# Value product in one piece per pair, and new engine orders in two attention phases

### What is the reference?

```python
# second phase: 8 heads of 64, 5 experts, 2 selected
wv = _topk_mask(gl_v, SEL) * jax.nn.sigmoid(gl_v)
xv = jnp.einsum('btd,edk->btek', x, Wv)
v = jnp.einsum('bthe,btek->bhtk', wv, xv)
probs = jax.nn.softmax(jnp.einsum('bhid,bhjd->bhij', q * scale, k), axis=-1)
attn = jnp.einsum('bhij,bhjd->bihd', probs, v)
out = jnp.einsum('bthe,bthk,ekd->btd', mask_o, attn, Wo)

# third phase: 16 heads, 3-dimensional queries and keys, values of 8
scores = jnp.einsum('bhtd,bhsd->bhts', q3, k3) * scale + q_on_dir[..., :, None] * k_on_dir[..., None, :]
scores = jnp.where(causal, scores, -jnp.inf)
attn = jax.nn.softmax(scores, axis=-1)
out = jnp.einsum('bhts,bhsd->bhtd', attn, v)
return out.transpose(0, 2, 1, 3).reshape(b, t, c) @ wo
```

### What was edited?

In the third phase the two halves of a pair's value product (`meet(p, 0)`, `meet(p, 1)`) stand side by side on TensorE; fills, scores and small products are dealt anew around them, with different orders for even and odd pairs. The small products get other slots (`plan`), and ScalarE, VectorE and GpSimd take their work in an order that matches. In the second phase some small products and VectorE pieces get other slots, and ScalarE makes one exponential earlier, ahead of the copy of the attention. Nothing is computed differently.

```diff
-    USES = {0: "xnT", 1: "v0", 2: "back2", 4: "v1", 5: "v2", 6: "v3", 7: "q0", 9: "k1", 10: "q1", 11: "q2", 13:
-            "back3", 16: "k0", 18: "y0", 19: "y1", 20: "y2", 21: "out", 22: "back0", 24: "back1", 29: "q3", 30:
-            "k3", 31: "k2"}
-    PIECES = {1: ["stats"], 2: ["prodA2", "prodB2"], 4: ["first_sum2", "xn"], 6: ["take_v0", "beats", "count1",
-              "count2"], 8: ["count3", "count4", "take_v1"], 10: ["pick"], 11: ["second_sum2"], 13: ["prodA3",
-              "prodB3", "first_sum3"], 16: ["second_sum3"], 18: ["weights0"], 19: ["weights1"], 23: ["add_out",
-              "prodA0", "prodB0"], 25: ["second_sum0", "prodA1"], 26: ["prodB1"], 27: ["weights2"], 28:
-              ["first_sum1"], 29: ["weights3"], 31: ["second_sum1"]}
+    USES = {0: "xnT", 1: "v0", 2: "back2", 4: "v1", 5: "v2", 6: "v3", 7: "q0", 10: "k1", 11: "q1", 12: "q2", 13:
+            "back3", 16: "k0", 17: "y0", 18: "y1", 19: "y2", 20: "out", 22: "back0", 26: "back1", 29: "q3", 30:
+            "k2", 31: "k3"}
+    PIECES = {2: ["prodA2", "prodB2", "stats"], 3: ["first_sum2"], 4: ["xn"], 6: ["take_v0", "beats", "count1",
+              "count2"], 8: ["count3", "count4", "take_v1"], 9: ["pick", "second_sum2"], 13: ["prodA3", "prodB3",
+              "first_sum3"], 14: ["second_sum3"], 18: ["weights0", "weights1"], 23: ["add_out", "prodA0",
+              "prodB0"], 25: ["second_sum0"], 26: ["prodA1"], 27: ["prodB1", "weights2"], 28: ["first_sum1"], 31:
+              ["second_sum1", "weights3"]}
...
                         exp_ahead(i + 1, 0)
+                        exp_ahead(i + 1, 1)
                         if i == T - 2 and not (kind == "first" and p == 0):
                             pair_att(g - 1, (p - 1) % PAIRS, read_by(b, p, kind))
-                        exp_ahead(i + 1, 1)
+                        small(2 * i + 3)
                         move(i + 1, 0)
-                        small(2 * i + 3)
                         move(i + 1, 1)
...
         if 0 <= n < B:
-            put(0, 1, "c1")
+            put(0, 0, "c1")
             put(4, 0, "back0")
             put(6, 1, "back1")
         if 1 <= n <= B:
             put(1, 0, "back2")
             put(3, 0, "back3")
             put(3, 1, "turn")
-            put(5, 1, "out")
+            put(6, 0, "out")
         if n + 1 < B:
-            put(4, 1, "c0")
+            put(5, 0, "c0")
         if n + 2 < B:
-            put(1, 1, "proj")
+            put(2, 0, "proj")
             put(2, 1, "v")
...
# GpSimd
-                    if p == 0 and 0 <= kind < B:
+                    if p == 1 and 0 <= kind < B:
                         c_parts(n, 1, use_of(n, kind, "c1") + 1)
...
# ScalarE, third phase: the small item of a slot now stands inside a pair's exponentials
+                for p in range(PAIRS):
+                    exponentials(p, 0, 2)
+                    small(p, 0)
+                    exponentials(p, 2, 4)
                     if p == 2 and kind + 2 < B:
                         second_part(use_of(n, kind, "proj") + 1)
-                    if p % 2 == 1 and p >= 3 and here:
+                    if p % 2 == 1 and p >= 3 and 0 <= kind < B:
                         take_out(n, p // 2 - 1)
                     if p == 1 and 1 <= kind <= B:
                         take_out(n - 1, GROUPS - 1)
-                    name, m = use_at(n, kind, p, 1)
-                    if name:
-                        run_use(name, batch_of(name, n), m)
+                    exponentials(p, 4, 5)
+                    small(p, 1)
...
# TensorE, third phase
-                for p in range(PAIRS):
-                    here = 0 <= kind < B
-                    if here:
-                        second(n, p, 0, par)
...
-                    if here:
-                        second(n, p, 1, par)
-                    meet(p, 0)
...
-                        second(n, p, 2, par)
...
                     ahead(p, 0)
-                    if here:
-                        second(n, p, 3, par)
...
+                for p in range(0, PAIRS, 2):
+                    last_fill(p)
+                    scores(p, 0)
+                    scores(p, 1)
+                    small(p, 0)
+                    ahead(p, 0)
+                    scores(p, 2)
+                    scores(p, 3)
+                    meet(p, 0)
+                    meet(p, 1)
+                    scores(p, 4)
+                    scores(p, 5)
+                    small(p, 1)
+                    ahead(p, 1)
+                    p += 1
+                    scores(p, 0)
+                    scores(p, 1)
+                    last_fill(p)
+                    small(p, 0)
+                    ahead(p, 0)
+                    scores(p, 2)
+                    scores(p, 3)
+                    meet(p, 0)
                     meet(p, 1)
                     ahead(p, 1)
-                    if here:
-                        second(n, p, 4, par)
-                        second(n, p, 5, par)
...
+                    scores(p, 4)
+                    scores(p, 5)
+                    small(p, 1)
...
# VectorE, third phase
+                    maxima(p, 0)
+                    if p == 7 and 1 <= kind < B:
+                        gate_stats_of(own, n, n - 1, use_of(n, kind, "out"))
+                    maxima(p, 1)
                     if p == 4 and kind + 3 < B:
                         xn_of(n + 3)
-                    if p == 2 and kind + 3 < B:
-                        stats_of(own, n + 3)
-                    if p - 1 in (1, 4, 6):
-                        if here:
-                            largest(n + 1, p, 2)
+                    if p in (0, 1, 2, 4):
+                        maxima(p, 2)
+                        if p == 2 and kind + 3 < B:
+                            stats_of(own, n + 3)
                         take(p - 1, 1)
                     else:
                         take(p - 1, 1)
-                        if here:
-                            largest(n + 1, p, 2)
+                        if p == 2 and kind + 3 < B:
+                            stats_of(own, n + 3)
+                        maxima(p, 2)
```

More of the change, by code:

```diff
@@ L1582, in step, with small, exponentials @@
             def step(n, kind):
-                for p in range(PAIRS):
-                    here = 0 <= kind < B
-                    name, m = use_at(n, kind, p, 0)
+                def small(p, late):
+                    name, m = use_at(n, kind, p, late)
                     if name:
                         run_use(name, batch_of(name, n), m)
-                    if here:
-                        for i in range(5):
+                def exponentials(p, first, end):
+                    if 0 <= kind < B:
+                        for i in range(first, end):
                             exps(n, p, i)
+                for p in range(PAIRS):
+                    exponentials(p, 0, 2)
+                    small(p, 0)
+                    exponentials(p, 2, 4)
                     if p == 2 and kind + 2 < B:
                         second_part(use_of(n, kind, "proj") + 1)
-                    if p % 2 == 1 and p >= 3 and here:
+                    if p % 2 == 1 and p >= 3 and 0 <= kind < B:
                         take_out(n, p // 2 - 1)
@@ L1721, in meet, with last_fill, scores, small @@
                         out_part(n - 1, GROUPS - 1, p, second_half, nxt)
-                for p in range(PAIRS):
-                    here = 0 <= kind < B
-                    if here:
-                        second(n, p, 0, par)
+                def last_fill(p):
                     if kind + 1 < B:
                         fill(n + 1, p, 2, nxt)
-                    if here:
-                        second(n, p, 1, par)
-                    meet(p, 0)
-                    name, m = use_at(n, kind, p, 0)
+                def scores(p, i):
+                    if 0 <= kind < B:
+                        second(n, p, i, par)
+                def small(p, late):
+                    name, m = use_at(n, kind, p, late)
                     if name:
                         run_use(name, batch_of(name, n), m)
-                    if here:
-                        second(n, p, 2, par)
-                    ahead(p, 0)
-                    if here:
-                        second(n, p, 3, par)
+                for p in range(0, PAIRS, 2):
[3 more added lines that the diff above has]
+                    small(p, 0)
+                    ahead(p, 0)
+                    scores(p, 2)
[15 more added lines that the diff above has]
+                    meet(p, 0)
                     meet(p, 1)
                     ahead(p, 1)
-                    if here:
-                        second(n, p, 4, par)
-                        second(n, p, 5, par)
-                    name, m = use_at(n, kind, p, 1)
-                    if name:
-                        run_use(name, batch_of(name, n), m)
+                    scores(p, 4)
+                    scores(p, 5)
+                    small(p, 1)
```

(22 more changed lines are left out.)

### Where does the old version spend its time?

The page is one execution under the profiler, slowest core; times in us unless marked ns, Lnnn a source line. Parts: engine busy times, 40 slices in busy tenths (PEclk is TensorE's granted clock), DMA queues, the critical chain, the costliest instruction groups (busy, mean ns, idle before and its releaser), DMA issues. The chain is left out here.

```text
span 2212.2 us, 47196 instructions
## 1 busy us (share of the span) xinstructions
PE 2030.8 (92%) x16753; PEld 1062.4 (48%) x16753; DVE 1801.0 (81%) x3160; ACT 1457.9 (66%) x3202; POOL 1192.0 (54%) x1306
## 2 busy tenths in 40 slices
PE   6999996999999999999999999956999999999876
PEld 3666661444444444444444444433455555555343
DVE  6777763899888898888988888868888888888544
ACT  5777742777677777677777677733777777777741
POOL 5544424566687666776667866312555555554410
PEclk9999995999999999999999999976999999999997
DMA  2000000000000000000000000002212221222166
GB/s 82 6 2 2 2 2 16 1 1 0 0 0 0 0 0 0 0 0 0 0 0 0 0 0 1 1 11 67 65 52 64 53 63 54 62 54 65 39 205 197
DMA packets 69568, 64.62 MB, mean 29 GB/s; under 512 B 9153, under 2 KB 59938, under 8 KB 69410
## 3 DMA queue, kind: packets, MB, share of 16 engines
q1 hardware_dynamic: 68498, 61.70, 9.5%
q10 hardware_dynamic: 912, 0.79, 0.1%
HBM read 44.90 MB, written 17.56 MB: 28 GB/s over the span
## 5 line engine op out<-in xcount | busy, mean ns | idle before, releaser
L737 POOL TENSOR_TENSOR b_vprod<-b_xvg,b_wv 128x1280 f32<-128x1280 f32 x124 | 320.0, 2601 | 274.0 <-DVE b_wv L1034 270.4
L1757 DVE TENSOR_REDUCE c_nmax<-banks 128x2 f32<-128x1024 f32 (+3 forms) x512 | 395.0, 816 | 48.7 <-PE banks L1624 46.4
L773 ACT ACTIVATE b_prob<-banks,b_nmax 128x512 f32<-128x512 f32 x512 | 350.4, 697 | 39.8 <-DVE b_nmax L1005 39.8
L1005 DVE TENSOR_REDUCE b_nmax<-banks 128x2 f32<-128x1024 f32 x256 | 307.2, 1220 | 67.9 <-PE banks L892 51.8
L1514 ACT ACTIVATE c_ex<-banks 128x512 f32<-128x512 f32 x512 | 278.5, 598 | 99.3 <-PE banks L1639 98.2
L1440 POOL TENSOR_SCALAR_AFFINE_SELECT c_ex<-c_ex 128x256 f32<-128x256 f32 x512 | 200.3, 406 | 265.0 <-ACT c_ex L1514 234.4
L784 ACT ACTIVATE b_probT<-banks 128x512 f32<-128x512 f32 x512 | 289.0, 612 | 74.3 <-PE banks L902 74.3
L902 PEld LDWEIGHTS banks<-ident,b_prob 128*128 128x128 f32 x2048 | 227.4, 142 | 164.0 <-ACT b_probT L784 86.4
L892 PE MATMUL banks<-b_k,b_q 64*128 64x512 f32 x1024 | 272.1, 635 | 14.3 <-ACT b_prob L773 11.4
L902 PE MATMUL banks<-ident,b_prob 128*128 128x128 f32 x2048 | 276.7, 278 | 3.4 <-ACT b_probT L784 3.4
L913 PE MATMUL banks<-b_probT,b_v 128*64 128x512 f32 x1024 | 275.5, 617 | 0.0
(11 more groups left out here) (265 smaller groups left out, 3637.2 us busy)
## 6 DMA issues: line engine op xcount, KB each, us to landing
d_w<-in_L_ffn_w SPq DMA_DIRECT2D x12, 1024.0 KB, 14.5
c_stack<-c_parts SPq DMA_DIRECT2D x186, 64.0 KB, 2.0
c_k<-c_stack SPq DMA_DIRECT2D x124, 96.0 KB
c_q<-c_stack SPq DMA_DIRECT2D x64, 96.0 KB
x<-in_L_attn_x SPq DMA_DIRECT2D x16, 256.0 KB, 2.8
early_w<-in_L_ffn_w SPq DMA_DIRECT2D x4, 1024.0 KB, 16.8
out<-x SPq DMA_DIRECT2D x16, 256.0 KB, 3.7
c_q<-c_shifts SPq DMA_DIRECT2D x64, 12.0 KB
```

The lines of the kernel that those rows point to most:

```text
L737: own.ran(nc.gpsimd.tensor_tensor(vprod[:, heads], xvg[:, i, 0:VC].rearrange("p (a e k) -> p a e k", a=1, e=E).to_broadcast([P, H // 2, E, ...
L773: nc.scalar.activation(prob[:, par, hh, i, :], PS[:, 2 * (i % 2) + hh, :], ACT.Exp, bias=nmax[:, par, i, hh:hh + 1], accum_out=den[:, h + ...
L1005: nc.vector.tensor_reduce(nmax[:, pr % 2, i, :], PS[:, 2 * (i % 2):2 * (i % 2) + 2, :], AX.X, ALU.max, negate=True).then_inc(max_ready, 1)
L1757: last = nc.vector.tensor_reduce(nmax[:, hf, t, hh:hh + 2], PS[:, buf:buf + 2, c0:c0 + (t + 1) * P], AX.X, ALU.max, negate=True)
```

### How long did it take before?

| | |
|---|---|
| time, median of 3 | 2213.14 us (2212.89 to 2216.27) |
| the profiled execution, its time | 2213.92 us |
| its span | 2212.2 us |
| TensorE busy | 2030.8 us (92%) |
| VectorE busy | 1801.0 us (81%) |
| ScalarE busy | 1457.9 us (66%) |
| GpSimd busy | 1192.0 us (54%) |

### What was predicted before the run?

In the third phase TensorE was taken to set the pace (192.7 of 200 us busy), VectorE close behind (178.2). 2213 - 16 (third phase) - 2 (second phase) = 2195 us, range 2176 to 2216.

### What happened to the run time?

Change in run time: -1.6%.

| | before | after |
|---|---|---|
| time, median | 2213.01 us (2211.70 to 2216.27) | 2178.82 us (2174.82 to 2183.27) |
| ratio, 95% interval | | 0.9844, 0.9821 to 0.9866 |
| span of the profiled execution | 2212.2 us | 2178.3 us |
| second phase, from 335.6 us to the last sum with `x` | to 1474.3 us | to 1447.7 us: 26.6 us less |
| third phase, from there to its last sum with `x` | 654.0 us | 645.8 us: 8.2 us less |

What follows compares the result with a forecast made beforehand.

Steps and rivals of the forecast that it cites:

- 2 us for the second phase: Second phase: TensorE's list hardly changes, its largest wait is 8.4 us over 800 us; 0 to 8 us less, 2 taken.
- The join of the value product: Third phase: a fixed 0.15 us is paid once per pair instead of twice, 19 us at most over 128 pairs.
- Half of the wait for the last exponential back: Third phase: a fill after the last scores covers half of TensorE's 19.1 us wait, 9 us less.
- The give-back to VectorE: Third phase: one solid product of about 1.2 us keeps fills from VectorE, with 22 us in 200 spare; 12 us lost.
- The third phase as a whole: Third phase: join, fill and give-back together make it 16 us less.
- The feared slower case: Second phase's late maxima or exponentials cost 1 us per batch, third's VectorE starves 0.2 us per pair: 2228 us; slower 0.15.

### Why the forecast had the direction and missed where the time lies

**The main cause.** The kernel took 2178.82 us against 2213.01 us, 34 us less, and most of it comes from the second phase: with that phase's part of the change alone the kernel took 2185.70 us, 27 us less. There a steady batch fell from 68.00 to 65.88 us. Two things made that, and the first is larger. VectorE's pieces (the parts into which its work on a batch is cut) in their new slots shorten its own time per batch from 60.8 to 57.9 us: this list alone brings the batch to 66.47 us and the kernel to 2196.07 us, 18 us less. ScalarE's new order, with an exponential ahead of a 0.59 us copy, then gives 0.6 us per batch, 11 us in all (2196.50 us with the slots of the second phase alone, 2185.70 us with this order too), but only on top of the new slots; alone it gave 2212.96 us, nothing. This fits the state after the first step: with VectorE's new slots alone TensorE has no wait left in the steady batches and is busy 662.3 of 664.7 us, so from there a stretched block of TensorE's costs time.

**Why VectorE's order counts.** VectorE's additions and small products take longer while GpSimd makes the mixed values: a product of 40 columns took 0.92 to 1.93 us before and 0.20 us with GpSimd's mixed values cut to 8 of 64 columns. With that work cut, every wait of TensorE for VectorE went, and the steady batch fell to 66.14 us. So 1.9 of the 68.0 us per batch hung on this meeting of the two engines. In the new slots that product of 40 columns costs 3.7 us per batch in place of 5.6, so less of it is met. Moving waits without this gives nothing: with ScalarE's order alone, with the last sum of a batch alone earlier, and with both, the batch stayed at 68.0 us and VectorE busy 60.6 to 61.0 us of it, while TensorE's waits over ten batches ranged from 10.6 to 19.2 us. The stretched product agrees with the Trainium skill, "SBUF — State Buffer", section "SBUF: two separate sides": VectorE and GpSimd share a pair of ports under an exclusive lock, and an instruction of VectorE with two inputs in SBUF waits for a GpSimd instruction that reads SBUF. The run with GpSimd nearly silent shows the wait, and VectorE's products with one input from the banks, 1.47 to 1.49 us in every case, show that VectorE isn't slowed as a whole; the lock itself no trace shows. Which of the moved pieces brings it wasn't separated, except that moving the last sum alone from slot 16 to 14 doesn't: 68.00 us per batch and 2216.61 us.

**The step that failed: 2 us for the second phase.** The forecast took TensorE's list in the second phase as nearly unchanged and its largest wait, 8.4 us in 800 us for the sum over the heads, as the most there was, and credited 2 us; 27 us came. The same list of waits held a second, 6.9 us for exponentials, that it left out. Together they are 15.3 us in 11 batches, 1.4 us per batch, or about 21 us over 15. And a wait in the middle of a block of products costs more than its idle time says: the block with 0.64 us of idle was 0.91 us longer than an unblocked one (2.83 against 1.92 us). Above all the forecast had no eye for durations. VectorE's time looked like work, and part of it was waiting inside the instruction.

**The join of the value product: right in size.** The forecast had said 0.15 us less per pair of heads once the two halves of its value product stand together, from a fixed part of 0.15 us in both halves. The halves took 0.78 and 0.57 us, the joined product takes 1.21 us: 0.14 us less. The Trainium skill, "TensorEngine Tiling (Array Packing)", section "Key Properties", says that a change of tiling mode drains TensorE; the fixed part agrees with it, though no run here shows the drain by itself. What the forecast didn't see is that the join by itself harms: with it alone the kernel took 2227.82 us, 14 us slower. The exponentials were no longer covered: TensorE waited 44.9 us for them in 14 batches, against 19.5 us before, and 5.5 us more for a piece of VectorE, while its own busy time fell by 17.3 us.

**Half of the wait for the last exponential back: wrong.** The forecast credited 9 of the 19.1 us that TensorE waited for the last exponential of a pair in the third phase, since a fill would now stand ahead of it. The wait grew from 18.4 to 23.2 us over 14 batches: 71 waits of at most 0.8 us became 44 of up to 1.1 us. TensorE's earlier arrival and the small copy that ScalarE now takes between a pair's exponentials are likely reasons; no run parts them.

**The give-back to VectorE: right in kind and size.** The forecast gave back 12 us of the third phase's gain because one solid product keeps fills from VectorE, which has little time to spare. TensorE's wait for row maxima went from 0.3 to 13.7 us over 14 batches. VectorE is busy 181.9 of 200 us there after the change, where it was 178.2, with the same work per batch in less time. That the cause is the solid product, as the forecast had it, and not the new orders around it, isn't shown.

**The third phase as a whole: over-sized.** The forecast had 16 us less. TensorE's busy time fell more than it had counted, from 472.6 to 444.2 us over 14 batches, of which the join is about 16 us (14 x 8 x 0.14; 17.3 us with the join alone); the rest, about 12 us, fits score products that now stand side by side on the two halves of the rows, which wasn't run apart. But 17 us came back as waits (23.4 to 40.3 us idle), so that 14 batches took 484.5 in place of 496 us, and the stretch up to the phase's first output grew by 3.9 us, with a granted clock of 0.74 in it in place of 0.78. That leaves 8 us in the profile of the whole change. With the third phase's part alone the kernel took 2200.39 us against 2212.91 us, 6 to 13 us less by the interval, and the phase 13 us less in its profile. So the term was too large, by 3 to 10 us.

**The sum.** 16 us for the third phase and 2 for the second had been forecast; 8 (up to 13 with that part alone) and 27 were measured. The total of 34 us stayed inside the range by luck: the range was wide on the fast side, and the term that was far too small met one that was too large. The feared slower case, maxima or exponentials that come late in the second phase, didn't happen: TensorE's waits over 11 batches there fell from 15.3 to 3.5 us.

### What carries over to other kernels?

When four orders of a loop give the same period while the waits change places, stop moving the waits: look for a nearly full engine whose busy time per round, hidden waiting included, is the same in all four, and test it by making it lighter. Compare the least and the largest duration of one form of instruction; where one and the same product takes 0.2 us or 1.9 us, it may be waiting inside itself, and silencing the engine beside it shows whether it does. Then its place against that engine is worth more than its length. Joining two pieces of work saves what lies between them, but the pieces they had covered must be covered anew, or the join costs more than it saves.

### What did the runs show of the hardware that was not expected?

A VectorE product of 128x40 in float32 with both inputs in SBUF takes 0.20 us when GpSimd is nearly silent and up to 1.98 us beside its products; an addition of 128x1280, both inputs in SBUF too, takes 1.48 to 2.55 us. A product of 128x1280 with one input from the banks stays at 1.47 to 1.49 us. The trace books the wait as busy time of VectorE: with GpSimd nearly silent that fell from 60.8 to 52.5 us per batch of the second phase. Beside VectorE, GpSimd's own addition of 128x512 (L746) took between 1.26 and 2.41 us.
